# Opening, loop and last groups of an audio layer in another order: second group's x in two pieces, first moments from PSUM

## The chip, the cores and the metric

One core of one Trainium2 chip runs the kernel. The metric is the device time of one execution in microseconds, the median of several. The profile is one further execution, with its own time.

## What is computed

For x of shape (32, 375, 256) the reference computes, in float32:

```python
h = low_pass(low_pass(x, h0), h0)            # 8 taps, stride 2, along the 375 tokens: (32, 99, 256)
qkv = layernorm(h) @ W_qkv.T
h = h + softmax(q @ k.T / 16) @ v            # within each of the 32 batches
u = round_to_1_256(layernorm(h) @ w1 + b1)   # 256 -> 1024
g = round_to_1_256(piecewise_linear_gelu(u)) # 33 breakpoints on [-4, 4]
h = h + round_to_1_256(g @ w2 + b2)          # 1024 -> 256
```

## The kernel before, in words

The 32 batches are worked on in eight groups of four, g0 to g7. Two levels of low pass are one banded matrix (`lowpass`, built in the opening from the taps), so a group's low pass is 16 matmuls from `xs` into PSUM bank pair `psA`. The 99 output tokens are packed in 4 lanes of 25.

A group then passes through these steps, each a small function on its engine. TensorE: `low_pass`, `transposes(g, 0)` of the normalised rows, `values`, `queries` (three float32r passes each, high and low parts), `scores`, `transpose_p`, `attend`, `transposes(g, 1)`, eight `up_chunk`s (w1) into the two halves of `psH`, `down(e, d, q)` (w2; column half d, first or second half q of the 1024), `transpose_out`. ScalarE: `copy_y`, `normalize` (first layer norm), `x1_high`, `x1_whole`, `copy_t`, `softmax`, `copy_v`, `copy_p`, `split_x2`, `quantize` (PSUM to int32 `kq`, one per up chunk), `gelu_here` and `gelu_next` (Gelu at the two ends of a segment), `unquantize` (to `gl_h`). VectorE: `moments_of`, `split_x1`, `row_tops`, `inverse_sums`, `residual` (h1), `normalize` (second layer norm), `split_x2`, `segments`, `rests`, `slopes`, `rises`, `lines` (the piecewise linear gelu, each on half a group), `round_out`, `finish` (last residual). GpSimd: `inverse_std`, which is `vareps` (L368), for the first norm also `shift` (L371, L379), and `rstd` by a power (L374). `remainders` does nothing with these inputs but count.

Each engine has one instruction queue, and the order in each is written out by hand in three functions: `opening()` (all of g0's attention, in halves of two batches with functions named `half_...`, and g1's attention), `iteration(k)` for k = 1 to 5, which works on the up chunks of g_k, the down part of g_(k-1), the attention of g_(k+1) and the low pass of g_(k+2), and `closing()` for the rest. `run` calls them. Semaphores alone tie the engines together.

In the opening the weights are also made ready: `copy_qk_high`, `copy_wv_high` on GpSimd; `w1_part(c)`, `w2_part(n)` as a high part on ScalarE and a low part on VectorE (L787), `qk_low` and `wv_low` on VectorE. `square_w1` (ScalarE), `column_norms` (TensorE) and `size_up` (VectorE) work out the bound that says whether the low part of the activations is needed; `activation_size` loads it into a register. `keep_busy` issues matmuls on ones whose result nobody reads. SP's queue loads taps, the halves of g0's x, W_qkv, w1, g1's x and w2, then one group's x per iteration, and stores results.

Of the kernel before, what the change touches and what calls it, by code (L numbers as in the profile page):

```python
# [38 lines left out]
P = 128  # L39
# [33 lines left out]
def audio_layer(nc, x, h0, w_qkv, w1, b1, w2, b2, out):  # L73
# [30 lines left out]
    with ExitStack() as ctx:  # L104
# [3 lines left out]
        def sem(name):  # L108
            return ctx.enter_context(nc.semaphore(name))
# [91 lines left out]
        lowpass_made = sem("lowpass_made"); first_own = sem("first_own"); second_own = sem("second_own"); biased = sem("biased"); qk_mm = sem("qk_mm"); wv_mm = sem("wv_mm")  # L201
# [31 lines left out]

        x_lead = [sem("x_lead_0"), sem("x_lead_1")]; x_rest = [sem("x_rest_0"), sem("x_rest_1")]
# [12 lines left out]
        def batches(i):  # L247
            return slice(i * HB, (i + 1) * HB)
# [78 lines left out]
        def _(pool):  # L327
# [62 lines left out]
            def opening():  # L390
# [4 lines left out]
                half_inverse_std(1, 0)  # L395
                inverse_std(g1, 0)
                half_inverse_std(1, 1)
                copy_wv_high()
# [8 lines left out]
            def closing():  # L407
                g7 = Group(NG - 1)
                inverse_std(g7, 1)
# [3 lines left out]
        def _(act):  # L413
# [8 lines left out]
            copy(own_taps[0:SIDE, :], taps[0:SIDE, 0:OWN]).then_inc(first_own, 1)  # L422
# [188 lines left out]
            def opening():  # L611
# [4 lines left out]
                copy_b1()  # L616
                half_y(1)
                half_x1(0)
                copy_wv()
                half_t(0)  # L620
                w1_part(0)
                half_x1(1)
                w1_part(1)
# [26 lines left out]
                x1_high(g2)  # L650
                quantize(g0, 4)
                x1_whole(g2)
                quantize(g0, 5)
                gelu_here(g0, 0)
                quantize(g0, 6)
# [6 lines left out]
            def iteration(k):  # L662
# [3 lines left out]
                copy_y(n)  # L666
# [3 lines left out]
                quantize(k, 1)  # L670
                copy_p(f)
# [3 lines left out]
                gelu_here(k, 0)  # L675
                normalize(n)
                gelu_next(k, 0)
                quantize(k, 4)
# [9 lines left out]
            def closing():  # L688
                g5, g6, g7 = Group(NG - 3), Group(NG - 2), Group(NG - 1)
                copy_v(g7)  # L690
                copy_t(g7)
                unquantize(g5, 0)
                quantize(g6, 0)
                softmax(g7)
                quantize(g6, 1)
                copy_p(g7)
# [3 lines left out]
                unquantize(g5, 1)  # L700
                gelu_next(g6, 0)
                quantize(g6, 4)
                quantize(g6, 5)
                round_out(g5, 0)
                quantize(g6, 6)
                quantize(g6, 7)
# [8 lines left out]
                quantize(g7, 4)  # L715
                gelu_here(g7, 0)
                gelu_next(g7, 0)
                quantize(g7, 5)
                quantize(g7, 6)
                unquantize(g6, 1)  # L720
                quantize(g7, 7)
                round_out(g5, 1)
                gelu_here(g7, 1)
                gelu_next(g7, 1)
                unquantize(g7, 0)
                round_out(g6, 0)
# [856 lines left out]
```

## Time and profile before

| | |
|---|---|
| median of 3 runs | 265.89 us (265.45 to 266.42) |
| the profiled execution's own time | 266.8 us |
| its span, first to last instruction | 265.0 us |
| mean granted TensorE clock | 0.991 |
| busy: TensorE, VectorE, ScalarE, GpSimd | 245.6, 219.3, 206.4, 37.2 us |

The time outside the span is 1.8 us. Busy time of TensorE counts the matmuls on ones too. L numbers are lines of the kernel. Where a line is a helper's (L415 copies, L787 low parts, L1178 three-pass matmuls), the tile named beside it tells the step.

### The profile page before, as it was taken

What the parts mean: (1) busy time and instruction counts of PE and PEld (TensorE: products, weight loads), DVE (VectorE), ACT (ScalarE), POOL (GpSimd) and SP (SyncE); (2) the same over time, 40 slices, a digit from 0 to 9 for tenths busy, and PEclk for the clock granted to TensorE, in tenths of its full rate; (3) what the DMA queues carried; (4) which work ended last, traced back from release to release, by engine and by line L of the source; (5) the groups of instructions that cost most, each with busy time, mean ns of one, the idle gap of its engine ahead of it and who ended that gap; (6) DMA issues with size and microseconds to landing.
All of it is one profiled execution on the core that took longest, in us unless ns stands there. A gap on an engine that the chain in (4) does not pass through costs nothing.

```text
span 265.0 us, 4292 instructions
## 1 busy us (share of the span) xinstructions
PE 245.6 (93%) x1534; PEld 221.4 (84%) x1534; DVE 219.3 (83%) x369; ACT 206.4 (78%) x301; POOL 37.2 (14%) x68
## 2 busy tenths in 40 slices
PE   6999689979999999999999999999999999989770
PEld 6585359878999979997999799988999899979760
DVE  7456857389998979898899979897989989999960
ACT  2265864899989788978898889879897998888710
POOL 4121404030032002300050003200320002000000
PEclk9999999999999999999999999999999999999996
DMA  6998919000720236002900290020001000000033
GB/s 165 320 310 219 278 20 281 0 0 2 216 71 2 62 87 203 1 25 71 255 2 1 64 273 14 2 61 2 0 2 57 6 0 2 0 0 2 0 97 87
DMA packets 21530, 21.63 MB, mean 82 GB/s; under 512 B 1038, under 2 KB 21252, under 8 KB 21509
## 3 DMA queue, kind: packets, MB, share of 16 engines
q1 hardware_dynamic: 20848, 20.94, 28.0%
q10 hardware_dynamic: 661, 0.41, 0.7%
q8 instruction: 13, 0.21, 0.3%
q14 instruction: 8, 0.07, 0.1%
HBM read 18.10 MB, written 3.24 MB: 81 GB/s over the span
## 4 chain that ended last, share of the span: by engine, by line
PE 64%; ACT 12%; DVE 10%; issue 6%; DMA 4%; POOL 1%; SPq 1%; DVEq 0%; ACTq 0%; POOLq 0%
PE psH L1178 18%; PE psB L1264 12%; PE psB L1178 6%; PE psC L1178 5%; PE psA L1199 4%; PE psC L1232 4%; PE psA L1246 3%; DMA xs<-in_x 3%; ACT g L522 3%; ACT gl_h L415 2%; PE psC L1208 2%; ACT g L515 2%; PE psB L1208 2%; DVE g L954 1%; DVE xn L899 1%
## 5 line engine op out<-in xcount | busy, mean ns | idle before, releaser
L1178 PE MATMUL psH<-x_h,w_h 128*128 128x400 f32 x128 | 46.9, 366 | 0.7 <-ACT kq L507 0.7
L1264 PE MATMUL psB<-gl_h,w_h 128*128 128x400 f32 x128 | 45.4, 355 | 1.6 <-ACT rounded_t L541 1.5
L1264 PE MATMUL psB<-gl_h,w_l 128*128 128x400 f32 x128 | 44.1, 345 | 0.0
L1178 PE MATMUL psH<-x_h,w_l 128*128 128x400 f32 x128 | 44.0, 344 | 0.0
L1178 PE MATMUL psH<-x_l,w_h 128*128 128x400 f32 x128 | 44.0, 344 | 0.0
L507 ACT ACTIVATE kq<-psH,b_q 128x400 int32<-128x400 f32 x64 | 36.8, 589 | 7.6 <-PE psH L1178 7.3
L368 POOL TENSOR_TENSOR vareps<-moments,eps 128x4 f32<-128x4 f32 x14 | 11.6, 831 | 161.2 <-DVE moments L892 161.2
L954 DVE TENSOR_TENSOR g<-g 128x1600 f32<-128x1600 f32 x16 | 29.2, 1823 | 3.7 <-ACT g L522 3.7
L1178 PEld LDWEIGHTS psH<-x_h,w_h 128*128 128x128 f32 x128 | 24.1, 188 | 6.8 <-issue 5.0
L968 DVE SCALAR_TENSOR_TENSOR seg<-g 128x1600 int32<-128x1600 f32 x16 | 29.2, 1824 | 0.4
L961 DVE SCALAR_TENSOR_TENSOR g<-kq,g 128x1600 f32<-128x1600 int32 x16 | 29.1, 1821 | 0.4
L515 ACT ACTIVATE g<-seg 128x1600 f32<-128x1600 int32 x16 | 24.7, 1542 | 4.2 <-DVE seg L942 4.1
L1264 PEld LDWEIGHTS psB<-gl_h,w_h 128*128 128x128 f32 x128 | 24.0, 188 | 2.5 <-ACT rounded_t L541 2.1
L415 ACT ACTIVATE gl_h<-seg 128x1600 fp32r<-128x1600 int32 x16 | 24.5, 1531 | 1.9 <-DVE seg L968 1.9
L522 ACT ACTIVATE g<-seg,next_seg 128x1600 f32<-128x1600 int32 x16 | 25.9, 1619 | 0.0
L1264 PEld LDWEIGHTS psB<-gl_h,w_l 128*128 128x128 f32 x128 | 24.1, 188 | 0.1
L1178 PEld LDWEIGHTS psH<-x_l,w_h 128*128 128x128 f32 x128 | 24.1, 188 | 0.0
L1178 PEld LDWEIGHTS psH<-x_h,w_l 128*128 128x128 f32 x128 | 24.0, 188 | 0.0
L1178 PE MATMUL psB<-wv_h,x_h 128*100 128x256 f32 x56 | 16.2, 289 | 0.0
L942 DVE TENSOR_SCALAR seg<-kq 128x1600 int32<-128x1600 int32 x16 | 15.6, 975 | 0.5 <-ACT kq L507 0.4
L1178 PE MATMUL psB<-wv_h,x_l 128*100 128x256 f32 x56 | 15.7, 281 | 0.0
L948 DVE TENSOR_SCALAR kq<-kq 128x1600 int32<-128x1600 int32 x16 | 15.6, 977 | 0.1
(159 smaller groups left out, 510.4 us busy)
## 6 DMA issues: line engine op xcount, KB each, us to landing
xs<-in_x SPq DMA_DIRECT2D x14, 512.0 KB, 6.1
xs<-in_x SPq DMA_DIRECT2D x7, 448.0 KB, 4.1
xs<-in_x SPq DMA_DIRECT2D x7, 384.0 KB, 7.2
g<-in_L_ffn_w SPq DMA_DIRECT2D x2, 1024.0 KB, 8.8
out<-h SPq DMA_DIRECT2D x20, 100.0 KB
xs<-in_x SPq DMA_DIRECT2D x4, 256.0 KB, 4.5
out<-h SPq DMA_DIRECT2D x6, 96.0 KB
seg<-in_L_attn_W_qkv SPq DMA_DIRECT2D x1, 512.0 KB, 5.3
```

Of the source, the lines that this page charges most:

```text
L368: nc.gpsimd.tensor_tensor(vareps[:, n, :], moments[:, n, :, 1], eps[:, :], ALU.add).then_inc(vareps_done[n], 1)
L415: return nc.scalar.activation(dst, src, ACT.Copy, scale=scale)
L507: nc.scalar.activation(kq[:, q, c % HALF, :], psH[:, c % 2, 0:COLS], ACT.Identity, bias=b1_q[:, c:c + 1], scale=QUANT).then_inc(k_ready, 1)
L515: nc.scalar.activation(g0[:, half, chunks, :], seg[:, half, chunks, :], ACT.Gelu, scale=1.0 / QUANT)
L522: nc.scalar.activation(g1[:, half, chunks, :], seg[:, half, chunks, :], ACT.Gelu, bias=next_seg[:, 0:1], scale=1.0 / QUANT).then_inc(gelu_ ...
L942: nc.vector.tensor_scalar(seg[:, half, chunks, :], kq[:, half, chunks, :], -SEG, None, ALU.bitwise_and).then_inc(seg_ready, 1)
L948: nc.vector.tensor_scalar(kq[:, half, chunks, :], kq[:, half, chunks, :], SEG - 1, None, ALU.bitwise_and).then_inc(rest_done, 1)
L954: nc.vector.tensor_tensor(g1[:, half, chunks, :], g1[:, half, chunks, :], g0[:, half, chunks, :], ALU.subtract).then_inc(slope_done, 1)
L961: nc.vector.scalar_tensor_tensor(out=g1[:, half, chunks, :], in0=kq[:, half, chunks, :], scalar=QUANT / SEG, in1=g1[:, half, chunks, :], o ...
L968: nc.vector.scalar_tensor_tensor(out=seg[:, half, chunks, :], in0=g0[:, half, chunks, :], scalar=QUANT, in1=g1[:, half, chunks, :], op0=AL ...
L1178: last = nc.tensor.matmul(dst, lhs(a, c), rhs(b, c), start=(n == 0), stop=(n == len(terms) - 1))
L1264: return nc.tensor.matmul(dst, w[:, c, d * P:(d + 1) * P], gl_h[:, c, :], start=((c, w) == (0, w2_h)), stop=((c, w) == (FC - 1, w2_l)))
```

## The change

It changes five things.

1. SP's queue: g1's x is loaded in two halves, each after the low pass of the same half of g0 (`conv_half[i]`), ahead of w1. w2 is issued only once w1 has landed.
2. The first moments of g0 (`half_moments(0, i)`) read the low pass in `psA` when it is done; ScalarE's copy `half_y(i)` then waits for these statistics, and `half_normalize(0, i)` for the copy.
3. ScalarE copies both halves of the taps to `own_taps`; VectorE copied one of them before.
4. The order in the opening and in the loop changes on all engines.
5. The loop ends two iterations earlier (k = 1 to 3), and `closing()` writes out an order of its own for what iterations 4 and 5 did and for the end.

```diff
-            for k in range(1, NG - 2):
+            for k in range(1, NG - 4):
...
-            sp.wait_ge(qkv_in, 16)
+            for i in range(2):
+                sp.wait_ge(conv_half[i], 1)
+                for j in range(BLOCKS):
+                    sp.dma_start(xs[0:x_rows[j], j, batches(i), :],
+                                 x_v[1, x_row[j]:x_row[j] + x_rows[j], batches(i), :]).then_inc(x_second[i], 16)
             sp.dma_start(w1_raw, w1.rearrange("(c p) f -> p c f", p=P)).then_inc(w1_in, 16)
-            load(Group(1))
+            sp.wait_ge(w1_in, 16)
             sp.dma_start(w2_raw, w2.rearrange("(c p) d -> p c d", p=P)).then_inc(w2_in, 16)
...
-            copy(own_taps[0:SIDE, :], taps[0:SIDE, 0:OWN]).then_inc(first_own, 1)
+            for side in range(2):
+                copy(own_taps[side * SIDE:(side + 1) * SIDE, :], taps[side * SIDE:(side + 1) * SIDE, side * OWN:(side + 1) * OWN]
+                     ).then_inc(own_made, 1)
...
             def half_y(i):
                 act.wait_ge(conv_half[i], 1)
+                act.wait_ge(bn_half[0][i], 1)
```

ScalarE's opening, from g0's second softmax half on, and VectorE's:

```diff
                 half_softmax(1)
+                square_w1()
                 copy_y(g1, tokens_H)
                 half_v(1)
+                w1_part(0)
                 half_p(1)
-                square_w1()
+                w1_part(1)
                 normalize(g1)
                 half_x2(0)
                 x1_high(g1)
+                x1_whole(g1)
                 half_x2(1)
-                x1_whole(g1)
+                copy_y(g2)
                 w2_part(0)
-                copy_y(g2)
+                copy_t(g1)
                 w2_part(1)
+                normalize(g2)
+                copy_v(g1)
+                softmax(g1)
+                copy_p(g1)
+                x1_high(g2)
                 quantize(g0, 0)
-                copy_t(g1)
-                softmax(g1)
-                copy_v(g1)
-                copy_p(g1)
                 quantize(g0, 1)
-                normalize(g2)
...
                 half_normalize(1, 0, h1_first)
+                size_up()
+                large_dve[0] = activation_size()
                 half_residual(1)
                 half_moments(1, 1, h1_first, h1_half[1])
-                size_up()
-                large_dve[0] = activation_size()
+                half_x2(0)
                 half_normalize(1, 1, h1_first)
-                half_x2(0)
+                split_x1(g1)
                 half_x2(1)
-                split_x1(g1)
+                wv_low()
                 moments_of(g2, 0, y[:, g2.par, :, :], y_ready)
+                w1_part(0)
+                w1_part(1)
                 w2_part(0)
-                wv_low()
                 row_tops(g1)
```

TensorE's opening: `half_transposes(0, 0)` stands ahead of `half_low_pass(1)`; seven matmuls on ones instead of five stand ahead of `product_qk`; `second_low_pass(0)` stands ahead of `half_attend(0)`, `column_norms` ahead of `half_attend(1)`, `low_pass(g2)` ahead of `half_transposes(1, 1)`. After that the order is `queries(g1)`, `values(g1)`, `scores(g1)`, up chunks 0 and 1 of g0, `transpose_p(g1)`, `transposes(g2, 0)`, `attend(g1)`, up chunks 2 to 7. Before it was chunk 0, `queries`, chunk 1, `scores`, `values`, `transpose_p`, chunk 2, `attend`, chunk 3, `transposes(g2, 0)`, chunks 4 to 7.

Loop: VectorE takes `row_tops(f)` ahead of `slopes(e, 1)`, and `rests(k, 0)` and `finish(e)` after `split_x2(f)`. ScalarE takes `copy_y(n)` after `quantize(k, 1)` and `quantize(k, 4)` ahead of `normalize(n)` and `gelu_next(k, 0)`. TensorE takes chunks 0 to 2 ahead of `low_pass(n)`.

Closing, the end of it on VectorE and ScalarE, and the start of g7's part on TensorE:

```diff
                 segments(g7, 1)
+                finish(g5)
+                lines(g7, 0)
                 rests(g7, 1)
-                lines(g7, 0)
-                remainders(g7, 0)
                 slopes(g7, 1)
                 rises(g7, 1)
                 lines(g7, 1)
+                remainders(g7, 0)
                 remainders(g7, 1)
-                finish(g5)
                 finish(g6)
...
+                transpose_out(g4)
                 pe.wait_ge(x2l_ready, NG - 1)
                 queries(g7)
                 pe.wait_ge(k_ready, FC * (NG - 3) + 7)
                 up_chunk(g6, 0)
                 pe.wait_ge(t_ready, NG)
                 scores(g7)
+                pe.wait_ge(x1_ready, NG)
+                values(g7)
```

Ahead of `row_tops(g7)` VectorE's new closing has `rises(g5, 0)`, `split_x1(g7)`, `split_x2(g6)`, `segments(g5, 1)`, `rests(g5, 1)`, `lines(g5, 0)`; behind it `slopes(g5, 1)`, `finish(g4)`, `rises(g5, 1)`, `inverse_sums(g7)`, `lines(g5, 1)` and then g6's and g7's steps in about the order of before.

## Rows read from the trace of the kernel before

**Rows 1.** The page: busy time by engine.
```profile
PE 245.6 (93%) x1534; PEld 221.4 (84%) x1534; DVE 219.3 (83%) x369; ACT 206.4 (78%) x301; POOL 37.2 (14%) x68
```
**Rows 2.** Busy us of PE, PEld, DVE, ACT, POOL by stretch; granted clock, DMA share, GB/s.
```profile
10.00:20.00 10.00, 9.78 (x62) 7.79 (x61) 5.63 (x16) 5.50 (x12) 2.38 (x5) 1.00 1.01 321
...
172.80:201.05 28.25, 28.25 (x188) 26.23 (x185) 25.61 (x43) 24.91 (x35) 4.03 (x6) 1.00 0.05 16
201.00:252.50 51.50, 48.63 (x283) 45.60 (x281) 48.81 (x51) 44.75 (x56) 1.86 (x2) 1.00 0.03 9
```
**Rows 3.** Timeline, first 11 us: start, duration, operation, idle before and its releaser.
```profile
3.65 0.67 DVE L751 COPY y<-taps 64x4 f32<-64x4 f32 x1 [0.81 <-DMA taps<-in_L_tok_h]
...
8.38 1.06 PE L1303 MATMUL psA<-xs,lowpass 112*32 112x512 f32 x8
...
10.15 0.75 DVE L795 BATCH_NORM_STATS2 stats<-y 128x6 f32<-128x256 f32 x2 [2.28 <-ACT y L415]
```
**Rows 4.** Timeline: g1's low pass, g0's second residual, the bound, the second norm.
```profile
23.62 1.92 PE L1188 MATMUL psH<-xs,lowpass 112*32 112x512 f32 x16 [0.27 <-DMA xs<-in_x]
...
30.08 0.88 DVE L826 SCALAR_TENSOR_TENSOR h<-psA,rinv,y 128x256 f32<-128x256 f32 x2 [0.88 <-PE psA L1355]
...
31.94 1.18 DVE L865 TENSOR_REDUCE bound<-psB 1x1 f32<-1x1024 f32 x1
...
34.61 0.74 DVE L805 TENSOR_SCALAR xn<-h,moments,rstd 128x256 f32<-128x256 f32 x2 [0.96 <-DVE large L872]
```
**Rows 5.** The chain that ended last, g1's attention to the loop: start, us, what.
```profile
39.22 2.18 PE psC L1178 x12
...
42.49 1.97 PE psC L1232 x16
44.46 2.82 PE psB L1178 x24
...
48.93 1.98 PE psA L1246 x8
...
58.74 1.09 PE psC L1208 x8
```
**Rows 6.** Timeline: GpSimd's norms of g1 and g2 with VectorE beside them.
```profile
28.65 0.28 POOL L368 TENSOR_TENSOR vareps<-moments,eps 128x4 f32<-128x4 f32 x1 [2.18 <-DVE moments L892]
...
41.07 1.19 DVE L787 TENSOR_TENSOR w_l<-g,w_h 128x1024 fp32r<-128x1024 f32 x1
41.24 1.09 POOL L368 TENSOR_TENSOR vareps<-moments,eps 128x4 f32<-128x4 f32 x1 [7.60 <-DVE moments L892]
...
42.88 1.01 POOL L374 TENSOR_TENSOR rstd<-vareps,minus_half 128x4 f32<-128x4 f32 x1
```
**Rows 7.** Timeline: ScalarE's softmax of g1, copy of its values, normalised g2.
```profile
45.31 0.34 ACT L489 ACTIVATE probs<-psC,minus_top 128x99 f32<-128x99 f32 x1 [2.99 <-DVE minus_top L920]
...
47.32 1.02 ACT L415 ACTIVATE vs<-psB 100x1024 f32<-100x1024 f32 x1 [0.61 <-PE psB L1178]
...
49.20 2.07 ACT L452 ACTIVATE xn<-y,shift,rstd 128x256 f32<-128x256 f32 x4
```
**Rows 8.** Timeline, one iteration: second normalisation, and the transposes behind it.
```profile
85.38 1.38 DVE L899 TENSOR_SCALAR xn<-h,moments,rstd 128x256 f32<-128x256 f32 x4
...
87.26 1.03 PE L1208 MATMUL psC<-ident,xn 128*128 128x128 f32 x8
```
**Rows 9.** Timeline: VectorE in the closing.
```profile
202.60 0.98 DVE L787 TENSOR_TENSOR x_l<-psC,x_h 128x800 fp32r<-128x800 f32 x1
...
209.72 0.56 DVE L916 TENSOR_REDUCE top<-psC 128x4 f32<-128x396 f32 x1
...
241.12 0.98 DVE L942 TENSOR_SCALAR seg<-kq 128x1600 int32<-128x1600 int32 x1
...
245.24 1.83 DVE L954 TENSOR_TENSOR g<-g 128x1600 f32<-128x1600 f32 x1 [0.37 <-ACT g L522]
...
250.77 1.22 DVE L993 SCALAR_TENSOR_TENSOR h<-psA,h 128x1024 f32<-128x1024 f32 x1
```

More of the change, by code:

```diff
@@ L688, in closing @@
             def closing():
[L689 to L696 removed]
+                g3, g4, g5, g6, g7 = Group(3), Group(NG - 4), Group(NG - 3), Group(NG - 2), Group(NG - 1)
+                quantize(g4, 0)
+                quantize(g4, 1)
+                copy_t(g5)
+                copy_v(g5)
+                unquantize(g3, 0)
+                softmax(g5)
+                copy_y(g6)
+                quantize(g4, 2)
+                copy_p(g5)
+                quantize(g4, 3)
+                unquantize(g3, 1)
+                gelu_here(g4, 0)
+                gelu_next(g4, 0)
+                quantize(g4, 4)
+                normalize(g6)
+                quantize(g4, 5)
+                quantize(g4, 6)
+                x1_high(g6)
+                x1_whole(g6)
+                split_x2(g5)
+                quantize(g4, 7)
+                copy_y(g7)
+                quantize(g5, 0)
+                gelu_here(g4, 1)
+                copy_t(g6)
+                quantize(g5, 1)
+                gelu_next(g4, 1)
+                softmax(g6)
+                quantize(g5, 2)
+                quantize(g5, 3)
+                unquantize(g4, 0)
+                copy_p(g6)
+                copy_v(g6)
+                gelu_here(g5, 0)
+                unquantize(g4, 1)
+                gelu_next(g5, 0)
+                quantize(g5, 4)
+                quantize(g5, 5)
+                normalize(g7)
+                quantize(g5, 6)
+                x1_high(g7)
+                x1_whole(g7)
+                split_x2(g6)
+                quantize(g5, 7)
+                gelu_here(g5, 1)
+                copy_t(g7)
+                gelu_next(g5, 1)
+                softmax(g7)
+                quantize(g6, 0)
+                unquantize(g5, 0)
+                copy_p(g7)
+                quantize(g6, 1)
+                copy_v(g7)
                 quantize(g6, 2)
@@ new lines, in closing @@
+                queries(g5)
+                pe.wait_ge(fin_ready, 3)
+                low_pass(g6)
+                pe.wait_ge(t_ready, NG - 2)
+                scores(g5)
+                pe.wait_ge(k_ready, FC * 4 + 1)
+                up_chunk(g4, 2)
+                pe.wait_ge(v_ready, NG - 2)
+                down(g3, 0, 0)
+                pe.wait_ge(k_ready, FC * 4 + 2)
+                up_chunk(g4, 3)
+                transpose_p(g5)
+                pe.wait_ge(k_ready, FC * 4 + 3)
+                up_chunk(g4, 4)
@@ new lines, in closing @@
+                pe.wait_ge(y_ready, NG - 1)
+                attend(g5)
+                down(g3, 1, 0)
+                down(g3, 0, 1)
+                down(g3, 1, 1)
+                pe.wait_ge(k_ready, FC * 4 + 4)
+                up_chunk(g4, 5)
+                pe.wait_ge(k_ready, FC * 4 + 5)
+                up_chunk(g4, 6)
+                pe.wait_ge(h1_ready, NG - 2)
+                transpose_out(g3)
+                pe.wait_ge(q_ready, DC * 3 + 1)
+                transposes(g6, 0, psB)
@@ new lines, in closing @@
+                pe.wait_ge(k_ready, FC * 4 + 6)
+                up_chunk(g4, 7)
+                transposes(g5, 1, psC)
+                pe.wait_ge(fin_ready, 4)
+                low_pass(g7)
+                pe.wait_ge(k_ready, FC * 4 + 7)
+                up_chunk(g5, 0)
+                queries(g6)
+                pe.wait_ge(k_ready, FC * 4 + 8)
+                up_chunk(g5, 1)
+                pe.wait_ge(k_ready, FC * (NG - 3) + 1)
+                up_chunk(g5, 2)
+                pe.wait_ge(t_ready, NG - 1)
@@ new lines, in closing @@
+                scores(g6)
+                pe.wait_ge(k_ready, FC * (NG - 3) + 2)
+                up_chunk(g5, 3)
+                pe.wait_ge(x1_ready, NG - 1)
+                values(g6)
+                transpose_p(g6)
+                pe.wait_ge(k_ready, FC * (NG - 3) + 3)
+                up_chunk(g5, 4)
+                pe.wait_ge(k_ready, FC * (NG - 3) + 4)
+                up_chunk(g5, 5)
+                pe.wait_ge(y_ready, NG)
+                attend(g6)
+                down(g4, 0, 0)
```

246 lines of the change are left out of this document (154 added, 92 removed).

## The prediction, made before the changed kernel was run

> **What bounds the kernel now.** I read the page first: TensorE is busy 245.6 of 265.0 us, VectorE 219.3 [rows 1]. Such shares hide stages, so next the table of busy time by stretch. In the loop an iteration takes 28.25 us and TensorE is busy for all of it, VectorE for 25.6, ScalarE for 24.9 [rows 2]; from about 60 to 201 us the bound is TensorE, and no order of the same matmuls can shorten that part. What can change is when the loop is entered, and the end. The chain that ended last gives the entry: `attend(g1)` at 48.93, then the residual, its statistics, GpSimd and the second normalisation lead to `transposes(g1, 1)` at 58.74, 9.8 us later, whatever TensorE does between [rows 5]. From 201.0 to 252.5 the bound is another: VectorE is busy 48.8 of 51.5 us [rows 2], and its timeline runs from `row_tops(g7)` at 209.72 to the last `lines`, which ends as `finish(g5)` starts at 250.8, with waits of at most half a microsecond [rows 9]. Behind that stand the last `down`, the last output and its stores, which the change leaves alone. So two numbers decide: when `attend(g1)` starts, and when the last `lines` ends.
>
> **The start.** VectorE's copy of the taps (0.67 us [rows 3]) goes; ScalarE's second copy is small and beside it. The band matrix is some 0.6 us earlier; with the one more matmul on ones, g0's first low pass comes at about 7.85 for 8.38. Statistics from PSUM then start when it ends, not after ScalarE's copy: 8.95 for 10.15, 1.2 us earlier. No row has statistics read from PSUM; from SBUF two take 0.75 [rows 3], and a residual read from PSUM 0.44 a piece (0.88 for two [rows 4]), so the price is between nothing and about 0.1; I take nothing, as it lies nearer to the first. But this lead is not kept. TensorE is busy 9.78 of the 10 us from 10 to 20 [rows 2], and two more matmuls on ones stand ahead of `product_qk`, which gains 0.2 at most; the second half's low pass falls behind the first half's transposes, 0.35 us later. I carry 0.3 to 0.4 us to 22 us.
>
> **g1's x.** `second_low_pass` waited only 0.27 us for its DMA [rows 4]. With x ahead of w1 that wait goes. The price is that w1 and w2 come later. At the 321 GB/s of the stretch [rows 2], the 3.7 MB of g0's x, W_qkv and the first half of g1's x end at about 14, the next 0.95 MB at 18, w1 (1.05 MB) at 21 to 22; its first reader, now `square_w1`, runs at 23.4. If w1 landed 1 us late it would cost that. I take nothing.
>
> **g0's second half.** ScalarE now does `square_w1` and `w1_part(0)` ahead of `half_p(1)`, so `half_attend(1)` comes about 0.8 later, and `size_up` with its load (1.18, three small operations, then 0.96 of waiting for the register [rows 4]) stands ahead of `half_residual(1)`: it starts at about 31.65 for 30.08. Late next is the second normalisation of that half: 3.0 us of statistics and GpSimd behind the residual, so 34.7 to 35.4, which is what it is now (34.61 to 35.35 [rows 4]), since now `size_up` stands between. TensorE fills the hole with `low_pass(g2)`. `queries(g1)` starts at 37.2. It is 39.22 now [rows 5], behind chunk 0, which has moved: against that chunk's 1.2 us the lead is 0.6 to 0.8.
>
> **g1's softmax.** From 37.2 TensorE has queries 2.2, values 2.8, scores 2.0 and two chunks 2.3 (one is the time between the queries' end at 41.40 and the scores at 42.49) [rows 5]: 46.5. Then it waits for the softmax, and ahead of the softmax ScalarE has `normalize(g2)`, 2.07, and `copy_v(g1)`, 1.02 [rows 7]. The first waits for GpSimd. g2's moments end at about 39.7 (the statistics are 1.9 behind `wv_low`). Then VectorE runs the low parts of w1, w1 and w2, 1.2 each, without a gap. What GpSimd does beside these is in the rows: `vareps` takes 0.28 alone and 1.09 beside one, ending 0.07 after it [rows 6]. If each of its operations waits so, they end at 40.8, 41.9, 43.9 (the power needs 0.9 more) and 44.1. Then `normalize(g2)` 46.2, `copy_v` 47.2, softmax 1.4 to 48.6, transposes and copy of p 49.7, `attend(g1)` at 49.9: 1.0 later than now. If GpSimd is not held up, `shift` is there at 42.0, the softmax starts at 45.1 behind `copy_v`, and `attend` at 47.9: 1.0 earlier. The row of 41.24 shows the hold, so I take a value near that end, +0.9. The Trainium skill (SBUF — State Buffer, Who interferes with whom) says that a VectorE instruction with two SBUF inputs contends with a GpSimd instruction that reads SBUF, and that the second to come fully blocks; by it the term is +1.0, without it −1.0.
>
> **From attend to the loop.** The chain of 9.8 us stays, but `rests(g0, 0)` now stands ahead of `normalize(g1)`, so that VectorE is busy up to the moment at which GpSimd's power is done. Between nothing and 0.9 (one more hold of the power); I take nothing, since GpSimd reads its operands before `rests` begins.
>
> **The loop, three iterations.** TensorE's work is the same. `quantize(k, 4)`, 0.5 us, is now ahead of `gelu_next(k, 0)`, which `slopes`, `normalize(f)` and `transposes(f, 1)` follow. The normalisation ends at 86.76 and the transposes start at 87.26 [rows 8]: the 0.5 just fits. `row_tops` ahead of `slopes` makes VectorE wait some 0.4 us, within its 2.6 of slack. Nothing, up to 0.3 an iteration.
>
> **The closing.** Up to the end of what was iteration 5 I followed the three queues; TensorE stays full, and VectorE ends `normalize(g6)` 1.1 us sooner than now. Then `rises(g5, 0)` (1.8) is ahead of `split_x2(g6)`, and `finish(g4)` (1.2) and a `segments` (1.0) are no longer: it ends at about 202.3 for 203.6 [rows 9]. `queries(g7)` waits for it (about 1.2 us of idle TensorE), then 2.2, a chunk 1.1 and scores 1.8: `row_tops(g7)` at 207.5 for 209.72. From here VectorE has no gap. Its list took 41.1 us (209.72 to 250.8), 1.5 of it waits; it loses these and gains what came before `row_tops` (`slopes(g5, 1)` 1.8 and `finish(g4)` 1.2) and `finish(g5)`, 1.22, which stood behind the last `lines` at 250.77 [rows 9]: 43.9. A last check by the end alone: `segments(g7, 1)` ends 3.1 us before the last `slopes`, the time of two gelus [rows 9]; with `finish`, `lines` and `rests` between, that is 1.2 + 1.8 + 0.9 = 3.9, so 0.8 more. 207.5 + 43.9 + 0.2 gives 251.6 for 250.8, +0.8; I take 0.75. Bounds: −0.5 (`finish(g5)` hidden and the head start kept) and +1.5.
>
> **Sum.** 0.9 + 0 + 0 + 0.75 = 1.65 on the profiled execution's 266.8 us (span 265.0 and 1.8 around it); its time is 0.9 above the median. On the median of 265.89 that is 267.5.
>
> **Rivals.**
> - *Neither hold nor stall in the opening.* GpSimd slips between the low parts, `attend(g1)` comes at 47.9; the closing still costs 0.75. Together −0.25: 265.6, no change. For it: `vareps` was held by one operation only, not by three in a row. Against: each of these three is like the one that held it. 0.20.
> - *Faster: VectorE's idle time in iterations 4 and 5 is used.* It idles 2.6 us in each [rows 2], and from 201 to 252.5 TensorE idles 2.9. If the new order keeps VectorE full there and `scores(g7)` is not late, its list begins 2 us sooner, and the last `lines` at 248.5 to 249; TensorE's own gaps allow up to 2.4. It decides if `row_tops(g7)` starts before about 206. That gives 263.5 to 265. For it: 5.3 us of idle VectorE ahead of a stretch which it bounds. Against: the loop's new order hands VectorE over 1.8 us further behind, as `rests` and `finish` are late in it. 0.30.
> - *Much slower.* The transposes of [rows 8] come 0.3 late in each iteration, and the power is held once more: +0.9 and +0.9 on the forecast, 269.3. 0.05.
>
> **Chances.** The forecast, slower by 0.9 to 2.7 us, 0.45. The measurement tells 0.3%, 0.8 us, from no change. Faster 0.30, same 0.20, slower 0.50. The forecast's own range is 266.8 to 268.6. For 8 in 10 it has to reach into the faster case and leaves out a part of that and of the last: 264.0 to 268.9.
>
> **What the profile after would show.** A gap of TensorE of 2 us before L1239 at about 47 to 49, with ScalarE's L452 late behind GpSimd; `attend(g1)` at 49.9; entry to the loop about 0.9 later; iterations of 28.25; VectorE waiting for L1232 before the last L916; and L993 between the last L942 and L968. If GpSimd's `shift` is done within 2.5 us of its moments, or if the last L916 starts over 3 us sooner against the loop's entry than now, the forecast is wrong on the fast side. If TensorE has gaps within iterations, it is wrong on the slow side.

## The result and the profile after

The changed kernel takes 274.88 us (median of 4, 274.69 to 277.08) against 266.02 (265.45 to 266.42) for the kernel before on the same chip: ratio 1.0338, 95% interval 1.03 to 1.0376. It is slower by 8.9 us; the forecast was 267.5 with a range up to 268.9. The direction was the likelier one, the size was over five times too small. A few executions of a kernel took over 1.5% longer than its fastest: the ratios and intervals leave them out, the medians don't. The profiled executions differ by 7.9 us of span, 272.9 for 265.0.

The page, busy time by engine, after:

```profile
PE 251.2 (92%) x1535; PEld 224.9 (82%) x1535; DVE 219.1 (80%) x368; ACT 206.0 (75%) x302; POOL 40.0 (15%) x68
```

TensorE is busy 5.6 us longer [rows 1]. That isn't more work (1535 matmuls for 1534): it is matmuls at the lower clock. Read by the stages of the forecast (start times in us, from the timelines of TensorE and VectorE):

| | before | after | differs by |
|---|---|---|---|
| `attend(g1)` | 48.93 | 54.21 | +5.28 (forecast +0.9) |
| first `transposes(g1, 1)`, entry to the loop | 58.74 | 65.11 | +1.09 more (forecast 0) |
| the same three iterations later | 143.75 | 150.55 | +0.43 more (0) |
| `row_tops(g7)` | 209.72 | 214.85 | −1.67 (forecast −2.2 for all from the entry) |
| last `lines` ends | 250.85 | 260.09 | +4.11 (+3.0) |
| last output computed | 257.85 | 267.83 | +0.74 (0) |
| end | 265.0 | 272.9 | −2.08 (0) |

So 6.4 of the 7.9 us are lost before the loop. The instructions of TensorE there, after (timeline; start, duration, and in brackets the idle time before it and what ended it):

```profile
35.56 3.33 PE L1303 MATMUL psA<-xs,lowpass 112*32 112x512 f32 x16 [2.21 <-DMA xs<-in_x]
38.82 0.89 PE L1417 MATMUL psC<-ident,xn 128*128 128x128 f32 x4
40.96 0.42 PE L1282 MATMUL psC<-x_h,qk_h 128*128 128x400 f32 x1 [1.25 <-issue]
...
52.24 0.68 PE L1343 MATMUL psC<-ident,probs 128*99 128x128 f32 x4 [2.05 <-ACT probs L500]
52.75 1.66 PE L1312 MATMUL psB<-ident,xn 128*128 128x128 f32 x8
54.21 2.98 PE L1350 MATMUL psA<-vs,probs_t 99*128 99x256 f32 x8
```

`low_pass(g2)` (L1303) waits 2.21 us for its DMA, a wait which the forecast did not have, and then takes 3.33 us; a low pass of the same 16 matmuls took 1.92 before [rows 4]. `queries(g1)` (L1282) starts at 40.96, forecast 37.2. The wait for the softmax (L1343) is there as forecast, 2.05 us, and behind it the same again: `attend` takes 2.98. What the clock did is in the table of stretches, after (start and end, length, busy time of the engines, granted clock, share and rate of the DMAs):

```profile
35.50:36.40 0.90, 0.84 (x8) 0.46 (x12) 0.90 (x2) 0.00 (x0) 0.00 (x0) 0.74 0.00 0
36.40:38.80 2.40, 2.40 (x12) 0.27 (x4) 0.04 (x1) 0.00 (x0) 0.00 (x0) 0.50 0.00 0
...
50.00:52.20 2.20, 0.19 (x2) 0.00 (x0) 0.00 (x0) 2.18 (x9) 0.00 (x0) 1.00 0.00 0
52.20:54.20 2.00, 1.96 (x12) 1.97 (x13) 0.18 (x1) 0.60 (x1) 0.00 (x0) 0.70 0.00 0
54.20:55.70 1.50, 1.50 (x5) 1.22 (x5) 0.00 (x0) 1.25 (x3) 0.00 (x0) 0.50 0.00 0
```

The clock falls to 0.50, which is 1.2 of 2.4 GHz, not in the gap but behind it, when the matmuls are back. Both gaps are so paid twice: 2.21 us of idle time and 1.4 more in `low_pass(g2)`, 2.05 and then 1.6 more in `transposes(g2, 0)` (1.66 for 1.03) and `attend(g1)` (2.98 for 1.97).

Where the DMA wait comes from is on SP's queue, after:

```profile
15.63 0.45 SPq L311 DMA_DIRECT2D g<-in_L_ffn_w  x1
22.95 0.37 SPq L313 DMA_DIRECT2D g<-in_L_ffn_w  x1
25.02 15.88 SPq L275 DMA_DIRECT2D xs<-in_x  x8
```

w1 is issued at 15.63. L312, the line in front of L313, waits for it to land: w2 is issued at 22.95, right ahead of g2's x at 25.02, and 1.05 MB of w2 share the DMA engines with it. In the kernel before w2 was issued at 15.43, ten microseconds ahead of g2's x.

GpSimd and the normalisation behind it, after:

```profile
43.37 1.09 POOL L373 TENSOR_TENSOR vareps<-moments,eps 128x4 f32<-128x4 f32 x1 [8.60 <-DVE moments L950]
44.41 1.18 POOL L376 TENSOR_TENSOR shift<-moments,minus_one 128x4 f32<-128x4 f32 x1
45.55 1.99 POOL L379 TENSOR_TENSOR rstd<-vareps,minus_half 128x4 f32<-128x4 f32 x1
47.68 0.20 POOL L384 TENSOR_TENSOR shift<-shift,rstd 128x4 f32<-128x4 f32 x1
...
43.20 3.47 DVE L843 TENSOR_TENSOR w_l<-g,w_h 128x1024 fp32r<-128x1024 f32 x3
...
47.91 2.08 ACT L463 ACTIVATE xn<-y,shift,rstd 128x256 f32<-128x256 f32 x4 [2.68 <-POOL shift L384]
```

This is the hold of [rows 6], three times over, as forecast: the three low parts take 1.2 us each, `vareps` and `shift` end with the first and the second of them, and the power ends 0.9 behind the third.

The closing, VectorE after (its waits from `row_tops(g7)` on, with both `finish`, L1051, that now stand inside the list):

```profile
214.85 0.57 DVE L974 TENSOR_REDUCE top<-psC 128x4 f32<-128x396 f32 x1 [1.93 <-PE psC L1336]
217.27 1.22 DVE L1051 SCALAR_TENSOR_TENSOR h<-psA,h 128x1024 f32<-128x1024 f32 x1
223.75 1.66 DVE L990 SCALAR_TENSOR_TENSOR h<-psA,rinv,y 128x256 f32<-128x256 f32 x4 [0.72 <-DMA out<-h]
230.88 1.38 DVE L957 TENSOR_SCALAR xn<-h,moments,rstd 128x256 f32<-128x256 f32 x4 [0.90 <-POOL rstd L379]
246.14 1.83 DVE L1012 TENSOR_TENSOR g<-g 128x1600 f32<-128x1600 f32 x1 [0.50 <-ACT g L533]
250.71 1.22 DVE L1051 SCALAR_TENSOR_TENSOR h<-psA,h 128x1024 f32<-128x1024 f32 x1
```

They answer to [rows 9]. The list took 45.24 us for a forecast of 44.1: the residual of g7 waits 0.72 for a store of the group whose slot it takes (g4's, whose `finish` is now behind `row_tops(g7)`), and the normalisation 0.90 for GpSimd.

### The profile page after: what moved, and what is told of

Read it like the earlier page. It is cut to its first block, busy times and chain, and to the rows that moved or that the text cites. A ratio compares the mean times of both kernels' runs of the same rounds, so it can differ in the third digit from the quotient of the medians.

```text
span 272.9 us, 4302 instructions
## 1 busy us (share of the span) xinstructions
PE 251.2 (92%) x1535; PEld 224.9 (82%) x1535; DVE 219.1 (80%) x368; ACT 206.0 (75%) x302; POOL 40.0 (15%) x68
## 4 chain that ended last, share of the span: by engine, by line
PE 65%; DVE 13%; DMA 5%; issue 5%; ACT 4%; POOL 4%; POOLq 1%; SPq 1%; DVEq 0%; ACTq 0%
PE psH L1282 16%; PE psB L1368 12%; PE psB L1282 5%; PE psC L1282 5%; PE psA L1303 5%; PE psA L1350 4%; PE psC L1336 4%; DMA xs<-in_x 3%; PE psC L1235 2%; DVE stats L944 2%; PE psB L1312 2%; POOL rstd L379 2%; PE psC L1312 2%; POOL vareps L373 2%; DVE g L1019 2%
## 5 line engine op out<-in xcount | busy, mean ns | idle before, releaser
L1368 PE MATMUL psB<-gl_h,w_h 128*128 128x400 f32 x128 | 46.0, 360 | 2.0 <-ACT gl_h L424 1.9
L1282 PE MATMUL psH<-x_h,w_h 128*128 128x400 f32 x128 | 46.9, 366 | 0.5 <-ACT kq L518 0.2
L1368 PE MATMUL psB<-gl_h,w_l 128*128 128x400 f32 x128 | 45.1, 352 | 0.0
L1282 PE MATMUL psH<-x_h,w_l 128*128 128x400 f32 x128 | 44.1, 345 | 0.0
L1282 PE MATMUL psH<-x_l,w_h 128*128 128x400 f32 x128 | 44.1, 344 | 0.0
L373 POOL TENSOR_TENSOR vareps<-moments,eps 128x4 f32<-128x4 f32 x14 | 9.9, 706 | 164.9 <-DVE moments L950 164.9
L1368 PEld LDWEIGHTS psB<-gl_h,w_h 128*128 128x128 f32 x128 | 24.6, 192 | 5.3 <-issue 4.7
L1282 PEld LDWEIGHTS psH<-x_h,w_h 128*128 128x128 f32 x128 | 24.1, 188 | 2.4 <-ACT kq L518 2.2
L1368 PEld LDWEIGHTS psB<-gl_h,w_l 128*128 128x128 f32 x128 | 24.8, 193 | 0.1
L1282 PEld LDWEIGHTS psH<-x_l,w_h 128*128 128x128 f32 x128 | 24.1, 189 | 0.1
L1282 PEld LDWEIGHTS psH<-x_h,w_l 128*128 128x128 f32 x128 | 24.1, 188 | 0.0
L379 POOL TENSOR_TENSOR rstd<-vareps,minus_half 128x4 f32<-128x4 f32 x14 | 17.2, 1229 | 0.6
L990 DVE SCALAR_TENSOR_TENSOR h<-psA,rinv,y 128x256 f32<-128x256 f32 x28 | 11.6, 477 | 6.7 <-PE psA L1350 5.3
L463 ACT ACTIVATE xn<-y,shift,rstd 128x256 f32<-128x256 f32 x28 | 14.5, 590 | 2.9 <-POOL shift L384 2.9
```

The source lines that it names most:

```text
L373: nc.gpsimd.tensor_tensor(vareps[:, n, :], moments[:, n, :, 1], eps[:, :], ALU.add).then_inc(vareps_done[n], 1)
L379: nc.gpsimd.tensor_tensor(rstd[:, n, :], vareps[:, n, :], minus_half[:, :], ALU.pow).then_inc(rstd_ready[n], 1)
L1282: last = nc.tensor.matmul(dst, lhs(a, c), rhs(b, c), start=(n == 0), stop=(n == len(terms) - 1))
L1368: return nc.tensor.matmul(dst, w[:, c, d * P:(d + 1) * P], gl_h[:, c, :], start=((c, w) == (0, w2_h)), stop=((c, w) == (FC - 1, w2_l)))
```

## The experiments

Times are medians, ratios are to the kernel before on the same chip, its median 265.83 to 266.45 from batch to batch. The theory was that the opening loses twice, by w2's wait and by the hold of GpSimd, with half clock behind each gap, and that the closing's cost is VectorE's list. The rivals: the new order of the engines is dear in itself; the closing is the loss.

**The opening or the closing.** The kernel before with the new `closing` on all engines (five iterations become three, and groups 4 to 7 are ordered apart), called the mix from here on:

```diff
-            for k in range(1, NG - 2):
+            for k in range(1, NG - 4):
```

> The kernel before, its opening and loop kept for k = 1 to 3, with the new closing on all engines. If the closing by itself costs (finish(g4) behind row_tops(g7), and its store ahead of the residual of g7; finish(g5) ahead of the last lines): +1 to +2.5 us on 266.0. If the whole loss is the opening's: within 0.5 us.

266.49 us, ratio 1.0002 (0.9964 to 1.004). The new closing nets nothing: 1.67 sooner at `row_tops(g7)`, 3.53 more in the list, 0.78 behind it, 2.48 less at the end. The opposite, the changed kernel with the old closing:

> The changed kernel's opening and loop, iterations again for k = 1 to 5, and the closing of before. If the opening and the loop carry the whole loss, as the new closing behind the old loop suggests (ratio 1.0002): 274 to 275.5 us, as the changed kernel. If the closing costs behind this loop alone, by the hand-over: 2 to 3 us less, 272 to 273.

277.08, ratio 1.0396 (1.0353 to 1.0438), 2.2 above the changed kernel, with intervals that overlap. Opening and loop carry the whole loss.

**w2's wait.** Two ways to take it away from the changed kernel:

```diff
             sp.dma_start(w1_raw, w1.rearrange("(c p) f -> p c f", p=P)).then_inc(w1_in, 16)
-            sp.wait_ge(w1_in, 16)
             sp.dma_start(w2_raw, w2.rearrange("(c p) d -> p c d", p=P)).then_inc(w2_in, 16)
```

> The changed kernel, w2's load issued right behind w1's and not once w1 has landed. Theory A (the opening is late because g2's x lands late: w2 is issued at 22.95, just ahead of g2's x at 25.0, and TensorE, idle for 2.4 us, then runs at half clock): w2 is out of the way, low_pass(g2) starts at about 33.5 instead of 35.6 and at full clock, and the whole comes 2.5 to 4 us earlier, 271 to 272.4 us against 274.9. Theory B (the loads are hidden, GpSimd held up by VectorE's low parts bounds the opening alone): less than 0.5 us.

The second leaves w2 out there and issues it behind g2's x:

> The changed kernel, w2's load issued behind g2's x, ahead of g3's. Theory A: g2's x has the queue to itself and lands before 33 us; 3.5 to 4 us earlier, 271 us, unless w2 is then late for its high part on ScalarE at about 38, which would give some of it back. Theory B: less than 0.5 us.

271.47 (1.0182, 1.0119 to 1.0245) and 271.39 (1.0148, 1.006 to 1.0236). Both take 3.4 us back. TensorE in the first:

```profile
33.92 1.92 PE L1302 MATMUL psA<-xs,lowpass 112*32 112x512 f32 x16 [0.56 <-DMA xs<-in_x]
48.95 0.68 PE L1342 MATMUL psC<-ident,probs 128*99 128x128 f32 x4 [2.04 <-ACT probs L499]
51.03 2.88 PE L1349 MATMUL psA<-vs,probs_t 99*128 99x256 f32 x8
```

`low_pass(g2)` 1.64 sooner and at full clock; the second gap stays. It is a matter of w2 standing ahead of g2's x, not of its distance from w1.

**The hold of GpSimd.** First, on VectorE:

```diff
+                row_tops(g1)
-                w1_part(0)
-                w1_part(1)
                 w2_part(0)
-                row_tops(g1)
```

with `w1_part(0)` and `w1_part(1)` behind `split_x1(g1)`.

> The changed kernel; on VectorE the two low parts of w1 stand behind split_x1(g1), where it waits 3.9 us, and the low part of w2's first half behind row_tops(g1), so that none runs beside GpSimd's norm of g2. Theory B (GpSimd held up): shift is there about 2 us sooner, the softmax of g1 too, and TensorE's gap of 2 us ahead of transpose_p goes with its half clock: 2.5 to 4 us earlier, 271 to 272.4 us. Theory A alone: the gap is only moved, less than 0.5 us.

271.86 (1.0181, 1.0091 to 1.0271). The wait of `transpose_p` is gone, though `low_pass(g2)` still waits for its x (2.85) and runs at half clock (3.05). But the parts now stood ahead of `half_x2(1)`, which `queries(g1)` needs; here that cost nothing, as `half_x2(1)` itself waited 2.17 for ScalarE behind the late low pass. A cleaner test came later: the parts stay behind g2's moments, and VectorE waits for g2's shift first.

```diff
                 moments_of(g2, 0, y[:, g2.par, :, :], y_ready)
+                dve.wait_ge(shift_made, 4)
                 w1_part(0)
                 w1_part(1)
-                w2_part(0)
                 row_tops(g1)
+                w2_part(0)
```

> The changed kernel in which VectorE waits for g2's shift before the low parts of w1, and the first low part of w2 stands behind row_tops(g1). GpSimd's four operations then run beside nothing. Theory A (the low parts hold them): they take 0.28, 0.37, 1.00 and 0.20 from the end of the moments at 43.3, shift is done by about 45.3 for 47.9, normalize(g2) ends at about 47.4, the softmax at 50.6 for 52.2, transpose_p waits 0.5 or less for 2.05, and attend(g1) starts at about 52.7; with full clock there the time is 2 to 3 below the changed kernel, 272 to 273. Theory B (they are late for another reason): shift stays at 47.9 and the time at 274.9.

270.99 (1.0144, 1.0093 to 1.0196). Its six executions spread with their mean granted clock: 268.68 to 271.87 us at 0.990 to 0.984, and 274.33 and 274.53 at 0.972. The profiled one is 268.68. GpSimd:

```profile
40.85 0.20 POOL L373 TENSOR_TENSOR vareps<-moments,eps 128x4 f32<-128x4 f32 x1 [6.22 <-DVE moments L950]
41.00 0.20 POOL L376 TENSOR_TENSOR shift<-moments,minus_one 128x4 f32<-128x4 f32 x1
41.15 1.01 POOL L379 TENSOR_TENSOR rstd<-vareps,minus_half 128x4 f32<-128x4 f32 x1
42.31 0.20 POOL L384 TENSOR_TENSOR shift<-shift,rstd 128x4 f32<-128x4 f32 x1
```

1.7 us from the moments to the shift, where the changed kernel took 4.6. Theory A holds; the gain is larger than it said (3.9 by the medians and about 5 by the ratios, for 2 to 3). Part of that is not the hold's: in this execution g2's x was also sooner, and `low_pass(g2)` (34.68, a wait of 1.47) ran at full clock. So `queries(g1)` starts 2.5 sooner (38.44). From there to `attend(g1)` (49.19) it is 10.75 us for 13.25 in the changed kernel: the other 2.5 are the hold with the half clock behind its gap.

**Half clock.** The changed kernel with 12 matmuls on ones ahead of `low_pass(g2)` and 11 ahead of `transpose_p(g1)`; they change no result.

```diff
+                pe.wait_ge(y_ready, 2)
+                keep_busy(psH[:, 1, 0:COLS], 12)
...
                 low_pass(g2)
...
+                pe.wait_ge(y_ready, 3)
+                keep_busy(psA[:, 0:2, :].rearrange("p b d -> p (b d)")[:, 0:COLS], 11)
                 transpose_p(g1)
```

> The changed kernel with 12 matmuls on ones ahead of low_pass(g2) and 11 ahead of transpose_p(g1), in the two gaps of TensorE; no wait is taken away. Theory C (the half clock behind each gap is set off by the idle time): the clock stays at 1.0, low_pass(g2) takes 1.9 us for 3.3, attend(g1) 2.0 for 3.0, and the whole comes 2 to 3 us earlier, 272 to 273 us. Rival: the clock falls there for another reason, or its time is hidden behind other engines: within 0.5 us of 274.9.

271.92 (1.0202, 1.016 to 1.0245), 3.0 us less, with both waits still there:

```profile
37.33 1.92 PE L1303 MATMUL psA<-xs,lowpass 112*32 112x512 f32 x16 [1.05 <-DMA xs<-in_x]
...
53.78 1.97 PE L1350 MATMUL psA<-vs,probs_t 99*128 99x256 f32 x8
```

The matmuls behind both gaps are back at the durations of full clock. In these two places the idle time ahead of them decides it. But the length of a gap alone doesn't say whether the clock falls. With the opening of the kernel before, `low_pass(g2)` took 1.92 in its own profile (at 36.01) and 3.50 in that of the run with the start alone (below). In both, TensorE was idle for 1.12 us just before:

```profile
36.51 0.69 PE L1316 MATMUL psC<-ident,xn 128*128 128x128 f32 x4 [1.12 <-issue]
37.13 3.50 PE L1202 MATMUL psA<-xs,lowpass 112*32 112x512 f32 x16
```

And in the next run TensorE stands idle for 2.27 us ahead of `queries(g1)` and goes on at full clock:

```profile
40.02 0.42 PE L1281 MATMUL psC<-x_h,qk_h 128*128 128x400 f32 x1 [2.27 <-issue]
```

**Both mended.** The first edit for w2 with the first for the low parts:

> The changed kernel with both edits: w2's load right behind w1's, and the low parts of w1 and w2 away from GpSimd's norm of g2. If the two are independent causes: 3.4 + 3.0, 268 to 269 us, attend(g1) at about 49. If they share one cause (the clock behind either gap, or the softmax's place in ScalarE's queue): not below 270.5 us.

270.46 (1.0158, 1.0117 to 1.0198). Less than hoped, and the place of the low parts is a part of why: in its timeline `half_x2(1)` starts at 39.35, behind 2.35 us of low parts, 1.1 after ScalarE's part of it was done. I then put everything found so far together, with the loop and closing of before and `finish(g5)` early (below):

> The new opening with what the runs so far found mended (w2 without its wait, VectorE's low parts of w1 apart, matmuls on ones in the two gaps ahead of low_pass(g2) and transpose_p(g1)), and behind it the loop and the closing of before, with finish(g5) early. Theory A (wait, hold and half clock are the whole loss of the opening): attend(g1) at 49.5 or sooner, and the time within 1 of the kernel before with the early finish, 265.0 to 266.5. Theory B (the new order has a cost of its own, some 1 to 2 us): attend(g1) at 50.5 to 51.5, and 266.5 to 268.

268.85 (1.0106, 1.0073 to 1.014), `attend(g1)` at 52.6: later even than theory B had it (50.5 to 51.5), but for another reason. The two rows of matmuls on ones take 2.42 and 2.16 us in its timeline and now stood in the way, since the gaps that they were to fill were gone. So once more without them, and with the low parts behind the shift:

> The new opening with two edits (w2's load without its wait; the low parts of w1 behind g2's shift, that of w2 behind row_tops) and no matmuls added, and behind it the loop and the closing of before with the early finish(g5). Theory A (w2's wait and the hold are the whole loss of the opening, half clock following from them): attend(g1) at 49.0 to 50.0 and 265.0 to 266.5, level with the kernel before. Theory B (the new order of the opening costs 1 to 2 us even so, as g0's second half is later): attend(g1) at 50.5 or later and above 266.8.

265.51 us, ratio 0.997 (0.9943 to 0.9996). TensorE:

```profile
33.74 1.92 PE L1207 MATMUL psA<-xs,lowpass 112*32 112x512 f32 x16 [0.49 <-DMA xs<-in_x]
37.50 0.42 PE L1186 MATMUL psC<-x_h,qk_h 128*128 128x400 f32 x1 [1.25 <-DVE x_l L792]
48.21 1.97 PE L1254 MATMUL psA<-vs,probs_t 99*128 99x256 f32 x8
```

`attend(g1)` at 48.21, 0.7 sooner than before [rows 5]. Against the kernel before with the early `finish(g5)` alone (ratio 0.996, below) the time is level: with two faults mended the new opening is no dearer than the old, and no faster by what these runs can tell. `queries(g1)` at 37.50 is where the forecast had it. The mended opening was not run with the new loop and closing.

**The loads alone.** The kernel before with only SP's part: g1's x in two pieces behind the halves' low passes, then w1, then w2; TensorE waits for the pieces.

```diff
-            sp.wait_ge(qkv_in, 16)
+            for i in range(2):
+                sp.wait_ge(conv_half[i], 1)
+                for j in range(BLOCKS):
+                    sp.dma_start(xs[0:x_rows[j], j, batches(i), :],
+                                 x_v[1, x_row[j]:x_row[j] + x_rows[j], batches(i), :]).then_inc(x_second[i], 16)
             sp.dma_start(w1_raw, w1.rearrange("(c p) f -> p c f", p=P)).then_inc(w1_in, 16)
-            load(Group(1))
```

> The kernel before in which SP alone is changed at the start: g1's x in two pieces behind the two halves' low passes, then w1, then w2 without a wait; TensorE waits for the pieces, and no engine's order changes. Theory A (the loads ahead of w1 are harmless by themselves): second_low_pass waits nothing for 0.27, everything behind stays, and the time is within 0.3% of before. Theory B (w1 comes too late for ScalarE's and VectorE's first parts, which in this order read it at about 21 us): attend(g1) is 1 to 3 us later, about 268.

274.99 us, ratio 1.0296 (1.0252 to 1.0341). ScalarE and TensorE:

```profile
24.47 1.06 ACT L419 ACTIVATE w_h<-g 128x1024 fp32r<-128x1024 f32 x1 [6.97 <-DMA g<-in_L_ffn_w]
...
26.02 3.01 PE L1326 MATMUL psC<-x,kq 128*128 128x200 f32 x8 [6.10 <-issue]
```

ScalarE's first part of w1 waits 6.97 us, everything of g0's second half is behind it, and TensorE, idle for 6.10, comes back at half clock (3.01 us for 1.59). With w2's wait added:

> The same with the wait for w1 ahead of w2's load, as the changed kernel has it. Theory A (the wait alone, in whichever order of the engines, makes g2's x late): low_pass(g2) waits about 2 us for its DMA, starts at about 35.5 and runs at half clock, attend(g1) is 1 to 3 us later than in the run without the wait, and the time 1 to 3 us above it. Theory B (only the new order of the engines makes g2's x late or dear): the two runs agree within 0.3%.

274.25 (1.0277, 1.0218 to 1.0336), w1 there 1.25 sooner (23.22), as w2 doesn't share with it. The two runs can't be told apart, so theory A of this one is wrong: here g2's x is issued only at 33.16, ten microseconds behind w2, and w2 is not in its way. The wait is dear where g2's x follows closely, as in the changed kernel (2.1 us behind w2). With the early `finish(g5)`:

> The first of these runs (x ahead of w1) with finish(g5) early as well, the candidate to be faster than both kernels. Theory A (the two edits add up): the early finish gave 0.4%, so 0.3 to 0.8% below before by what the loads give. Theory B (the lead of g1's x is lost before attend(g1), or w1 is late): as the early finish alone, 265.3, or up to 2 above.

273.29 (1.0234, 1.0193 to 1.0275): 1.7 less, the loss stays. So the loads ahead of w1 cost 3% in the old order of the engines, and nothing in the mended opening, where ScalarE's and VectorE's parts of w1 are moved back.

**The start alone.** The kernel before with both copies of the taps on ScalarE and the first moments from PSUM:

> The kernel before with the new start alone: both halves of the taps copied by ScalarE, first moments from PSUM. By the forecast its lead of 0.5 us at the first low pass is used up by 22 us: within 0.4 us of before. Rival: the lead is carried to the loop, 0.5 to 1.0 us faster.

267.03 (1.0024, 0.9992 to 1.0056): no gain that can be told. The profiled execution, 268.57, is the one with the fall to half clock shown above.

**The loop alone.** The kernel before with the new `iteration` on all engines:

> The kernel before with the loop's new order on every engine, in all five iterations; opening and closing are the old ones. After - before shows iterations of 28.40 for 28.25 us, and the mix of the new opening and loop with the old closing lost 2.5 us from the entry to the last row_tops over five iterations. Theory A (the order itself costs: VectorE hands over later, and normalize and quantize(k, 4) lie ahead of what TensorE waits for): some 0.15 to 0.5 us an iteration, +0.8 to +2.5 in all, about 267.5. Theory B (the loop is as long in either order, and the loss came from where the two orders are joined): within 0.5 of before.

268.74 (1.011, 1.0074 to 1.0145). Two of its iterations in the table of stretches:

```profile
87.89:116.31 28.42, 28.42 (x186) 26.16 (x186) 26.03 (x43) 24.88 (x35) 3.37 (x6) 1.00 0.29 83
116.31:144.70 28.39, 28.39 (x185) 26.15 (x184) 25.95 (x43) 24.88 (x35) 3.37 (x6) 1.00 0.30 82
```

28.4 for 28.25 [rows 2], TensorE busy throughout, so about 0.16 an iteration, 0.8 for five. The other 1.7 of the 2.56 from the entry to `row_tops(g7)` is where the old closing joins: there TensorE waits 0.57 for a quantised chunk (no such wait before) and 1.37 for g7's softmax (0.32). Neither theory has it alone.

**The list of the closing.** In the mix with the new closing VectorE waits 1.93 us before `row_tops(g7)`, and `finish(g4)` stands behind it:

```diff
+                finish(g4)
                 row_tops(g7)
                 slopes(g5, 1)
                 remainders(g5, 0)
-                finish(g4)
```

> The kernel before with the new closing, in which finish(g4) stands ahead of row_tops(g7) instead of behind it. In the profile of that mix VectorE waits 1.93 us for scores(g7) right there (208.19), and finish(g4) takes 1.22 behind it (210.61). Theory A (the new closing lengthened VectorE's list by putting that work behind row_tops): row_tops(g7) stays at 208.2, the list is 43.4 for 44.66, and the time falls by 1.0 to 1.4 against the mix, to 265.1 to 265.5, about 0.8 below the kernel before. Theory B (something else, ScalarE or the last down, sets the last lines within a few tenths): the time moves less than 0.5 from 266.5.

266.59 (1.0002, 0.9968 to 1.0037), the list 44.67 for 44.66. The 1.2 us are out of the list and back in it as waits, 0.90 of them for ScalarE's `quantize`, so that g7's residual starts 8.35 us behind `row_tops(g7)` for 8.34. VectorE:

```profile
206.85 1.22 DVE L1043 SCALAR_TENSOR_TENSOR h<-psA,h 128x1024 f32<-128x1024 f32 x1
208.87 0.57 DVE L966 TENSOR_REDUCE top<-psC 128x4 f32<-128x396 f32 x1 [0.80 <-PE psC L1328]
...
216.05 0.99 DVE L992 TENSOR_SCALAR seg<-kq 128x1600 int32<-128x1600 int32 x1 [0.90 <-ACT kq L511]
```

Theory A falls: this part is paced by g7's chain through ScalarE and TensorE, not by the sum of VectorE's work.

**The stores at the end.** In the mix with the new closing, `finish(g5)` back behind the last `lines`:

> The kernel before with the new closing, but finish(g5) stands behind the last lines again, as in the kernel before. Theory A (the early finish(g5) costs VectorE's list 1.2 us and gives back about 2 at the end, as g5's stores have then left SP's queue ahead of g7's): the last lines end 0.5 to 1.2 sooner, the stretch behind the last finish is 6.5 to 7.1 for 4.7, and the time is 0.8 to 1.5 above the mix with the whole new closing (266.49), about 267.5. Theory B (the end's gain came from something else in the new closing): the stretch stays at 4.7 to 5.0, and the time falls to about 265.6.

267.61 (1.005, 1.0016 to 1.0083), 1.1 above the mix, with intervals that overlap. The time is as theory A said, its stretch is not. The end stays at 4.70 (the mix has 4.67); the list is 0.5 shorter and the last output 0.5 further behind it (8.28 for 7.78). From `row_tops(g7)` to the end both traces take 57.1 us. They differ by 1.3 because the loop is entered later (60.18 for 58.88), behind a `low_pass(g2)` of 3.53, at half clock, for 1.92. So in the new closing the place of `finish(g5)` is not shown to cost or give anything. And the one line moved in the kernel before:

```diff
                 slopes(g7, 1)
+                finish(g5)
                 rises(g7, 1)
                 lines(g7, 1)
                 remainders(g7, 1)
-                finish(g5)
```

> The kernel before with only finish(g5) moved on VectorE, from behind the last lines to behind the last slopes. Theory A (stores that are issued in a bunch cost the end): the last lines ends up to 1.2 us later, the bunch of g5's and g6's stores at 252.02 is two bunches, the last finish to the end takes 5.0 to 5.5 for 7.15, and the time falls by 0.5 to 1.0, to about 265.2. Theory B: only the cost shows, +1.2, about 267.2.

265.30 us, ratio 0.996 (0.9933 to 0.9986): faster than both kernels. SP's queue, before and then this one:

```profile
252.02 3.00 SPq L280 DMA_DIRECT2D out<-h  x6
256.97 2.91 SPq L286 DMA_DIRECT2D out<-h  x4
```

```profile
248.82 5.47 SPq L280 DMA_DIRECT2D out<-h  x4
257.79 1.58 SPq L286 DMA_DIRECT2D out<-h  x4
```

The last four issues took 2.91 us when six others had been issued in the 5 us before, and 1.58 when g5's were out sooner. From the last output to the end it is 4.33 for 7.15; the last `lines` is 0.85 later. In these traces the slow issues go with how close the six stand ahead of the four: in the run before this one they began 6.23 us ahead, and the four took 1.58 too.

## Why the prediction was wrong

- **w1 and w2 are late: "I take nothing". This is the step that failed.** I priced only who reads w1, and only by the rate of the queue (21 to 22 us; it landed at about 22.9). The new line `sp.wait_ge(w1_in, 16)` also holds w2, and puts w2's load right ahead of g2's x, whose reader `low_pass(g2)` I had at 33.5 to 35.4. It started at 35.56 after a wait of 2.21. Taken away, 3.4 us come back.
- **A gap costs only its own length.** So the sum has it, for the gap that it forecast and for none else. Behind both gaps the granted clock was 0.50: `low_pass(g2)` 3.33 for 1.92, `attend(g1)` 2.98 for 1.97. Filled, 3.0 us come back. Together these two make `queries(g1)` 3.8 later than forecast, and `attend(g1)` 4.3.
- **The hold of GpSimd, +0.9: right in place and mechanism, too small in size by the half clock behind its gap.** Held or not was to be worth 2.0 us between `queries(g1)` and `attend(g1)`; it was 2.5. The shift came 4.6 us after the moments (forecast 4.4) and 1.7 in the run without the parts. By the Trainium skill (SBUF — State Buffer, Who interferes with whom) a VectorE instruction with two SBUF inputs contends with a GpSimd instruction that reads SBUF, and the one that comes second waits for the other's end. The trace agrees: 1.09, 1.18 and 1.99 us beside them, 0.20, 0.20 and 1.01 without.
- **g0's start: right.** The first low pass at 7.87 (forecast 7.85), the statistics from PSUM 0.76 us (0.75 from SBUF, [rows 3]), g1's second low passes without a wait, the residual of the second half at 31.77 (31.65). That the lead is lost again was right too; the edits alone gave nothing.
- **From attend to the loop, 0: wrong by 1.1,** of which 1.0 is `attend` itself at half clock. Residual to transposes was 7.8 for 7.7.
- **The loop, "nothing, up to 0.3 an iteration": 0.14 to 0.17.** In the bound, not in the sum.
- **The closing, +0.75: the sum was mis-sized.** To `row_tops(g7)` it gained 1.67 (forecast 2.2), the list grew 4.1 (forecast 3.0, without the waits for the store and for GpSimd), 0.74 came behind it, where TensorE ran at half clock (matmuls of 0.54 us for 0.34) after a wait of 1.92 for the last gelu, and 2.08 went at the end, where the last four store issues took 1.58 for 2.91. I had called that end unchanged. The early `finish(g5)` shortens it in the kernel before; in the new closing it is as short without. Its net alone, 0, is closer to the forecast than its parts.
- **Rivals.** "Faster by VectorE's idle time" needed `row_tops(g7)` before 206; without the opening's loss it comes at 208.2. "Much slower" named the loop and one more hold; the time was above it, by another way. No case had a late load of g2.

What stays open: which matmuls of TensorE's iteration are the 0.16 us dearer, and when the clock falls. One program falls to half clock behind the same short gap in some executions and not in others, and the spread of up to 6 us in the run with the hold removed goes with the granted clock. So a difference of 1 to 2 us between two profiles can be one such fall, and it has to be looked for before a change is given the credit. The version that does best here is the kernel before with `finish(g5)` moved, 0.4% below it; the mended opening with it is level (265.51).

## What to carry to other kernels

When a load is moved or gets a wait, follow its queue on past its own reader: here the price fell on g2's x, two transfers behind the new wait, and the load order in the old order of the readers cost 3%. A gap ahead of matmuls costs its length and can cost most of it again in slow ones (1.4 and 1.6 us behind gaps of 2.2 and 2.1), so price both; fill it only while it is there. Look at which stores stand right ahead of the last ones, and take work out of an engine's list only after seeing which chain paces it.

## What the runs showed of the hardware

- Behind some idle stretches the granted clock was 0.50 once the matmuls were back: behind 6.10 us 8 matmuls of the scores took 3.01 us for 1.59, behind 2.21 the 16 of `low_pass` 3.33 for 1.92, and behind 1.12 in one execution 3.50. Behind 0.49, 1.47 and, in another execution, 1.12 us `low_pass` took 1.92, and behind 2.27 the queries ran at full clock.
- Four store issues on SP took 2.91 us (six stores issued from 4.95 us before), 1.58 in the changed kernel (L287), with `finish(g5)` early, and where six stores had been issued from 6.23 us before. From the last output to the end it was 7.15 us, and 5.07, 4.33 and 4.70.
- Statistics of two 128x256 pieces cost the same from PSUM (0.76) as from SBUF (0.75).
